# Graph attention layer on a sparse adjacency: two sorted groups of row tiles become three, and lists go to their sorted places by matrix products

**Profile.** One profiled execution on the slowest core, in us unless ns is written; L12 is line 12 of the kernel. 1 busy time (PEld: TensorE's weight loads), 2 busy tenths in 40 slices (PEclk: granted clock), 3 DMA queues, 4 the chain that ended last, 5 costly groups with the idle time before them and its releaser, 6 DMA issues. The chain is left out here.

```text
span 710.7 us, 8067 instructions
## 1 busy us (share of the span) xinstructions
PE 479.7 (67%) x2222; PEld 370.5 (52%) x2222; DVE 449.2 (63%) x1117; ACT 321.6 (45%) x673; POOL 368.7 (52%) x390
## 2 busy tenths in 40 slices
PE   3899869833324533157999608579689897799991
PEld 1565445522213322035788507557577785678881
DVE  7355555573327898987779307899687984971112
ACT  1543344342245653372455306445355563566552
POOL 6311111127577444282787677488788788412213
PEclk9999999976655876668899958879999998999996
DMA  7999999999999989862520536145645346000001
GB/s 252 368 393 393 361 399 385 405 363 386 318 352 411 398 333 345 317 229 68 168 59 7 172 98 188 45 126 170 197 135 152 119 141 193 24 15 16 24 15 47
DMA packets 56431, 152.53 MB, mean 215 GB/s; under 512 B 14479, under 2 KB 30351, under 8 KB 48192
## 3 DMA queue, kind: packets, MB, share of 16 engines
q1 hardware_dynamic: 36656, 96.54, 36.1%
q0 software_dynamic: 19728, 55.44, 24.7%
HBM read 137.68 MB, written 21.27 MB: 224 GB/s over the span
## 5 line engine op out<-in xcount | busy, mean ns | idle before, releaser
L514 POOL DMA_INDIRECT ring<-rec_scratch,rec x157 | 182.7, 1164 | 47.9 <-issue 47.3
L572 ACT ACTIVATE adj_b_sb<-adj_i_sb 128x2048 bf16<-128x2048 int32 x64 | 122.1, 1908 | 149.9 <-DMA adj_i_sb<-in_adj 140.3
L1159 PE MATMUL bank<-w_sb,uT 128*128 128x256 f32 x512 | 127.4, 406 | 4.2 <-ACT uT L646 4.1
L1146 PE MATMUL bank<-h1T,w_sb 128*128 128x256 f32 x512 | 123.9, 394 | 8.0 <-ACT uT L646 8.0
L1077 PE MATMUL bank<-adj_b_sb,bit_diag 128*128 128x256 bf16 x512 | 82.4, 331 | 55.7 <-DVE adj_b_sb L755 39.5
L1159 PEld LDWEIGHTS bank<-w_sb,uT 128*128 128x128 f32 x512 | 102.4, 205 | 22.0 <-ACT uT L646 7.3
L1146 PEld LDWEIGHTS bank<-h1T,w_sb 128*128 128x128 f32 x512 | 99.3, 198 | 25.8 <-issue 12.1
L1077 PEld LDWEIGHTS bank<-adj_b_sb,bit_diag 128*128 128x128 bf16 x512 | 59.0, 118 | 77.7 <-issue 34.8
L510 POOL DMA_INDIRECT ring<-rec_scratch,rec x32 | 50.4, 1575 | 79.4 <-issue 68.3
L646 ACT ACTIVATE uT<-bank,b_sb 128x256 f32<-128x256 f32 x128 | 58.2, 475 | 59.5 <-PE bank L1146 59.4
L1120 PE MATMUL bank<-ident,ctx 128*128 128x128 f32 x64 | 15.3, 327 | 94.4 <-DVE ctx L920 94.4
(11 more groups left out here) (121 smaller groups left out, 670.9 us busy)
## 6 DMA issues: line engine op xcount, KB each, us to landing
adj_i_sb<-in_adj SPq DMA_DIRECT2D x64, 1024.0 KB, 9.1
rec_scratch<-y_sb SPq DMA_DIRECT2D x12, 512.0 KB, 8.4
rec_scratch<-uT SPq DMA_DIRECT2D x10, 512.0 KB, 8.0
rec_scratch<-ring SPq DMA_DIRECT2D x10, 512.0 KB, 7.1
ring<-in_xT SPq DMA_DIRECT2D x32, 128.0 KB, 7.8
ring<-rec_scratch,rec POOLq DMA_INDIRECT x189, 4.4
y_sb<-in_x SPq DMA_DIRECT2D x12, 128.0 KB, 6.8
uT<-in_x SPq DMA_DIRECT2D x10, 128.0 KB, 7.5
```

The source lines that it names most:

```text
L514: pool.indirect_dma_start(ring[:, u + 2 + i, :], None, kv_rows, bass.IndirectOffsetOnAxis(rec[:, s, i:i + 1], 0), bounds_check=2 * N - 1, ...
L572: nc.scalar.activation(adj_b_sb[:, t % 2, half * HALF:(half + 1) * HALF], adj_i_sb[:, i % AB, :], ACT.Square, accum_out=row_sum[:, t, half ...
L1146: ins = nc.tensor.matmul(ff1_ps_at(u, f), w1_sb[:, k, f * P:(f + 1) * P], h1T[:, k, :], start=k == 0, stop=k == KD - 1)
L1159: nc.tensor.matmul(ff2_bank(u, i)[:, 0:D], uT[:, f, i * P:(i + 1) * P], w2_sb[:, f, :], start=f == 0, stop=False)
```

**Old kernel.**

- time, median of 3 runs: 713.56 us (713.16 to 714.68)
- profiled execution: its time / its span: 712.54 / 710.7 us
- busy: PE / DVE / ACT / POOL: 479.7 / 449.2 / 321.6 / 368.7 us
- first and last list write of GpSimd: 160.8 and 387.0 us
- first gather issued: 186.0 us
- last cast of adjacency starts: 316.5 us
- first ReLU of the feed-forward: 325.6 us
- bytes moved by DMA: 152.5 MB, 215 GB/s on average

**Task.**

```python
mask = adj.astype(jnp.float32) + jnp.eye(n, dtype=jnp.float32)
q = (h @ Wq.T + bq).reshape(n, 8, 32)      # k and v alike
scores = jnp.einsum('nhd,mhd->hnm', q, k) / jnp.sqrt(32)
scores = jnp.where(mask[None, :, :] == 0, -1e9, scores)
attn = jax.nn.softmax(scores, axis=-1)
ctx = jnp.einsum('hnm,mhd->nhd', attn, v).reshape(n, 256)
h1 = _layer_norm(h + ctx @ Wo.T + bo, ln1_g, ln1_b)
ff = jax.nn.relu(h1 @ W1.T + b1) @ W2.T + b2     # 256 -> 1024 -> 256
return _layer_norm(h1 + ff, ln2_g, ln2_b)
```

**Patch.**

- Three groups of 10, 10 and 12 tiles are sorted, not two of 14 and 18. Their slots come to 172, not 157.
- The lists no longer pass through memory. From each row's rank VectorE makes a 0/1 matrix of its place in a tile (`to_place`) and copies of its list masked by its tile (`to_tile`), TensorE multiplies the two and sums over the tiles, and VectorE copies the sorted lists out of PSUM (`turns`, `turn_lists`, `take_lists`).
- Two tiles are listed ahead of the pipeline, not four. The other 20 are cast and packed in halves in steps 0 to 13 (`CASTS`), 4 halves a step at first, then 2 or 3.
- The second group is sorted in steps 4 and 5, the third in steps 13 to 16. PSUM banks and waits are set accordingly; the squares of the second norm go to a buffer in SBUF and no longer to the PSUM bank.

```diff
-    FIRST, SIZE = (0, 14), (14, 18)
+    FIRST, SIZE = (0, 10, 20), (10, 10, 12)
...
-    SLOTS = ((16, 7, 6, 6, 5, 5, 4, 4, 4, 3, 3, 3, 2, 2),
-             (16, 8, 7, 6, 6, 5, 5, 5, 4, 4, 4, 3, 3, 3, 3, 2, 2, 1))
-    ORDER = ((9, 12, 2, 6, 0, 7, 3, 13, 10, 8, 4, 11, 5, 1),
-             (17, 15, 0, 8, 2, 3, 9, 11, 5, 6, 10, 7, 12, 4, 1, 16, 13, 14))
+    SLOTS = ((16, 7, 6, 5, 5, 4, 4, 3, 3, 2),
+             (16, 7, 6, 5, 5, 4, 4, 3, 3, 2),
+             (16, 7, 6, 6, 5, 4, 4, 4, 3, 3, 2, 2))
+    ORDER = ((9, 8, 6, 7, 2, 5, 1, 3, 4, 0),
+             (6, 3, 9, 8, 0, 7, 4, 1, 5, 2),
+             (3, 5, 10, 9, 7, 4, 11, 0, 2, 1, 6, 8))
...
-    RU = 41
+    LISTED = (0, 6, 17)
+    RU = 42
...
-        step = max(n - 4, min(n - 2, ring_after[n] + 1), 0 if n < TG else (T - TG - 4) // 2 + 4)
+        free = ring_after[n] + 1
+        step = max(n - 4, min(n - 2, free + (free >= 4 and free % 2 == 0)), LISTED[group_of[n]])
...
+    BB = 5
...
-    AHEAD = 4
...
-    SORT = (T - TG - AHEAD) // 2 + 1
-    LISTS_OUT = {SORT + 2: range(0, 9), SORT + 3: range(9, 18)}
+    FLAG_STEP = 20
+    FF_STEP = 7
+    CASTS = (4,) * 4 + (3, 2, 3, 3, 2, 3, 2, 3, 3)
...
-    def pair_cast(n):
-        return TG + AHEAD + 2 * n if 0 <= n < (T - TG - AHEAD) // 2 else None
+    first_cast = [2 * (TG + AHEAD) + sum(CASTS[:n]) for n in range(len(CASTS) + 1)]
+    assert first_cast[-1] == 2 * T
+    pack_step = {i: 1 + n for n in range(len(CASTS)) for i in range(first_cast[n], first_cast[n + 1])}
+    list_step = {t: pack_step[2 * t + 3] for t in range(TG + AHEAD, T, 2)}
+    sort_step = {list_step[FIRST[g] + SIZE[g] - 2]: g for g in range(1, NG)}
...
+    LATE_UNIT = next(u for u in range(NU) if 2 * u + 8 >= max(sort_step) + 3)
+    def halves_cast(n):
+        return range(first_cast[n], first_cast[n + 1]) if n < len(CASTS) else range(0)
+    def packed_in(n):
+        return [i for i in pack_step if pack_step[i] == n]
+    def packed_late(i):
+        return list_step.get((i // 4 - 1) * 2) == pack_step[i]
+    def cleared_in(n):
+        return [i // 2 for i in packed_in(n) if i % 2 == i // 2 * P // HALF]
+    def listed_in(n):
+        return [t for t in list_step if list_step[t] == n]
...
-    list_dram = [nc.dram_tensor(f"list_scratch{g}", [SIZE[g] * P, REC], u32, kind="Internal").ap() for g in range(NG)]
...
         def words_ps(t):
             if t < TG:
                 return bank[4 + t % 4][:, 0:B]
-            return bank[4 + t // 2 % 2][:, t % 2 * B:(t % 2 + 1) * B]
+            pair = (t - TG) // 2
+            return bank[4 + pair % 2 if t < TG + AHEAD else 5][:, t % 2 * B:(t % 2 + 1) * B]
...
         def ff2_bank(u, k):
-            return bank[4 + k] if u else bank[4]
+            return bank[5] if k and u >= LATE_UNIT else bank[4]
...
         def sort_bank(g):
-            return (bank[2][:, :], bank[3]) if g == 0 else (bank[5][:, 508:512], bank[5])
+            at, to = ((3, 1), (3, 1), (5, 5))[g]
+            return bank[at][:, 508:512], bank[at][:, 0:NCOL[g]], bank[to][:, 0:SIZE[g] * REC]
...
-            def lists_load(g):
-                sp.wait_ge(lists_out, (FIRST[g] + SIZE[g]) * 16)
-                sp.dma_start(rec[:, FIRST[g]:FIRST[g] + SIZE[g], :], list_dram[g].rearrange("(p s) w -> p s w", p=P))\
-                  .then_inc(lists_in[g], 16)
...
-            lists_load(0)
...
-            def list_out(g, t):
-                pool.wait_ge(rank_ready, g + 1)
-                pool.indirect_dma_start(list_dram[g], bass.IndirectOffsetOnAxis(rank_u[:, FIRST[g] + t:FIRST[g] + t + 1], 0),
-                                        rec_list[:, t, :], None, bounds_check=SIZE[g] * P - 1,
...
         def _(act):
-            def cast(t):
-                for half in range(2):
-                    i = 2 * t + half
-                    act.wait_ge(adj_in[i % AB], i // AB * 16 + 16)
-                    wait(act, words_ready, t - 1)
-                    nc.scalar.activation(adj_b_sb[:, t % 2, half * HALF:(half + 1) * HALF], adj_i_sb[:, i % AB, :], ACT.Square,
-                                         accum_out=row_sum[:, t, half:half + 1]).then_inc(adj_cast, 1)
-            for t in range(TG + AHEAD):
-                cast(t)
+            def cast(i):
+                t, half = divmod(i, 2)
+                act.wait_ge(adj_in[i % AB], i // AB * 16 + 16)
+                wait(act, half_packed, i - BB + 1)
+                nc.scalar.activation(adj_b_sb[:, i % BB, :], adj_i_sb[:, i % AB, :], ACT.Square,
+                                     accum_out=row_sum[:, t, half:half + 1]).then_inc(adj_cast, 1)
...
                 act.wait_ge(y_ready, u * UNIT + k + 1)
-                nc.scalar.activation(ff2_bank(u, k)[:, 0:D], y_sb[:, u % YB, k, :], ACT.Square, scale=-float(D),
+                nc.scalar.activation(square_junk, y_sb[:, u % YB, k, :], ACT.Square, scale=-float(D),
                                      bias=sums[:, (u + 3) % 4, at:at + 1],
...
+                if n < FF_STEP:
+                    for i in halves_cast(n):
+                        cast(i)
...
-                if (t := pair_cast(n)) is not None:
-                    cast(t)
+                if n >= FF_STEP:
+                    for i in halves_cast(n)[0:2]:
+                        cast(i)
...
-                if (t := pair_cast(n)) is not None:
-                    cast(t + 1)
+                if n >= FF_STEP:
+                    for i in halves_cast(n)[2:]:
+                        cast(i)
...
+                link(nc.vector.tensor_tensor(placed[:, 0:NCOL[g]], in_class[:, 0:NCOL[g]], sort_bank(g)[1], ALU.mult))
                 link(nc.vector.tensor_reduce(rank[:, 0:z], placed[:, 0:NCOL[g]].rearrange("p (c t) -> p t c", c=CLASSES),
                                              AX.X, ALU.add))
                 link(nc.vector.tensor_copy(rank_i[:, 0:z], rank[:, 0:z]))
-                mark(nc.vector.tensor_scalar(rank_p[:, 0:z], rank_i[:, 0:z], P - 1, None, ALU.bitwise_and))
-                link(nc.vector.tensor_scalar(rank_s[:, 0:z], rank_i[:, 0:z], 7, None, ALU.arith_shift_right))
-                nc.vector.scalar_tensor_tensor(rank_u[:, FIRST[g]:FIRST[g] + z], rank_p[:, 0:z], float(z), rank_s[:, 0:z],
-                                               ALU.mult, ALU.add).then_inc(rank_ready, 1)
+                mark(nc.vector.tensor_scalar(rank_p[:, 0, 0:z], rank_i[:, 0:z], P - 1, None, ALU.bitwise_and))
+                link(nc.vector.tensor_scalar(rank_p[:, 1, 0:z], rank_i[:, 0:z], 7, None, ALU.arith_shift_right))
+                link(nc.vector.tensor_copy(place_of[:, :, 0:z], rank_p[:, :, 0:z]))
+                link(nc.vector.tensor_tensor(in_tile[:, 0:z, 0:z], slot_no[:, 0:z].unsqueeze(1).to_broadcast([P, z, z]),
+                                             place_of[:, 1, 0:z].unsqueeze(2).to_broadcast([P, z, z]), ALU.is_equal))
+            def turns(g):
+                z = SIZE[g]
+                if g == 0:
+                    dve.wait_ge(ring_cleared, 1)
+                if g == 2:
+                    dve.wait_ge(adj_cast, 2 * T)
+                nc.vector.tensor_tensor(to_place[g], place_no[:, :].unsqueeze(1).to_broadcast([P, z, P]),
+                                        place_of[:, 0, 0:z].unsqueeze(2).to_broadcast([P, z, P]), ALU.is_equal)\
+                    .then_inc(turned_to, 1)
+                nc.vector.tensor_tensor(to_tile[g], rec_list[:, 0:z, :].unsqueeze(2).to_broadcast([P, z, z, REC]),
+                                        in_tile[:, 0:z, 0:z].unsqueeze(3).to_broadcast([P, z, z, REC]), ALU.mult)\
+                    .then_inc(turned_to, 1)
+            def take_lists(g):
+                z = SIZE[g]
+                dve.wait_ge(turned, g + 1)
+                nc.vector.tensor_copy(rec[:, FIRST[g]:FIRST[g] + z, :].rearrange("p s w -> p (s w)"), sort_bank(g)[2])\
+                    .then_inc(rec_made, 1)
             def hold(g):
                 z = SIZE[g]
                 t0, t1 = FIRST[g], FIRST[g] + z
-                dve.wait_ge(lists_in[g], 16)
-                link(nc.vector.tensor_tensor(held_to[:, t0:t1, :], slot_no[:, :].unsqueeze(1).to_broadcast([P, z, S]),
+                dve.wait_ge(rec_made, g + 1)
+                link(nc.vector.tensor_tensor(held_to[:, t0:t1, :], slot_no[:, 0:S].unsqueeze(1).to_broadcast([P, z, S]),
                                              rec[:, t0:t1, S + 1:S + 2].to_broadcast([P, z, S]), ALU.is_lt))
                 nc.vector.tensor_scalar(held_to[:, t0:t1, :], held_to[:, t0:t1, :], 2 * BIG, -BIG, ALU.mult,
                                         ALU.add).then_inc(held_ready, 1)
...
             rank_rows(0)
+            turns(0)
+            take_lists(0)
             for t in range(TG, TG + AHEAD, 2):
                 clear_diagonal(t)
...
                     first_sum(n - 3)
-                if (t := pair_cast(n - 1)) is not None:
+                if (g := sort_step.get(n - 3)) is not None and n - 2 >= FF_STEP:
+                    take_lists(g)
+                    hold(g)
```

(169 more changed lines are left out.)

21 lines of the change are left out of this document (9 added, 12 removed).

**After the run.** New time over old: 0.963, so faster.

| | before | changed |
|---|---|---|
| time, median | 713.36 us | 686.01 us |
| ratio of the times | | 0.963 (95% interval 0.958 to 0.968) |
| span of the profiled execution | 710.7 us | 684.1 us |
| first gather / first scoring of a row tile | 186.0 / 197.2 us | 152.0 / 161.4 us |
| first ReLU of the feed-forward | 325.6 us | 271.7 us |

A forecast was written before the change was run, and what follows sets the result against it. Transfers were to set the pace up to the first sort, then mostly a chain of VectorE work and gathers, with a TensorE tail. 713.6 - 39 - 27 + 28 = 676 us, range 650 to 702.

The forecast's parts named there:

- An earlier start: Before the first gather: waiting for 10 tiles, not 14, and replacing the lists' memory round trip start gathers 39 us earlier.
- The second pause: At the second sort: lists come without 32 POOL writes, made while earlier rows are queued; the pause shrinks by 27 us.
- List building is only moved in between rows: In the row pipeline: list building only changes place, with no time priced; adjacency packing on TensorE costs little while VectorE leads.
- 15 more slots: In VectorE's main row steps: 172 slots, not 157, at 1.1 us a slot give back 16 us.
- Comparisons of three sorts: On VectorE at the sorts: the wide comparisons, estimated by their element counts, give back 12 us.
- The other side: In 13 steps: casts and packs on ScalarE and TensorE stall the feed-forward some 5 us each, 720 us; slower 0.06.
- the products for 17 us: Before the first gather: a 25 us round trip of lists through memory becomes 8 us of on-chip work, 17 us saved.
- the groups for 22 us: Before the first sort: it waits for 10 tiles, not 14, so 8.4 MB less at 385 GB/s, 22 us.

**Why the prediction held, and which of its terms were off.**

Forecast were 676 us (650 to 702) from 713.6, measured 686.0: direction and range held, but of 38 us gain forecast only 27 came. The main cause of the gain: the row work starts 36 us earlier (first scoring at 161.4 us instead of 197.2), and the pause of 40.0 us between row tiles 13 and 14, where the kernel before waits for its second sort, becomes 14.6 us. The start is earlier because 12 tiles are listed ahead of it and not 18, and both are shorter because each small group's lists are sorted by a few products, at the later sorts while rows are queued. The main cause of the loss against it: list building that used to be done before the rows now stands between them on VectorE (10.6 us of it ahead of tile 13), and 15 more slots. Start and pause together gave 61 us, forecast were 66; given back were 35 us, forecast were 28.

- **An earlier start, forecast 39 us.** The first gather came 34 us earlier (186.0 to 152.0). The rank is there 19.2 us earlier (its conversion to integers starts at 140.0 instead of 159.2 us; 4 tiles less to load were priced at 22), and from there to the first gather it takes 12.0 us instead of 26.8, so 14.8 are saved and not 17. The products alone took 6.0 us, with the granted clock at 0.55 in that stretch, so nearly all at the lower level, 1.2 GHz, after TensorE had worked 1.2 of the 16.4 us ahead of them:

```profile
144.51 6.02 PE L1179 MATMUL bank<-ring 128*128 128x180 f32 x20 [5.34 <-DVE ring L886]
```

The first scoring moved by 36 us, and not by the gathers alone: VectorE ends the list building ahead at 161.2 us, with two tiles ahead instead of four, and scores tile 0 at once. With the lists through memory and all else as changed it scored tile 0 at 173.3 us, so 12 us of the 36 hang on the products.

- **The second pause, forecast 27 us.** Right: 25.4 us less from tile 13 to 14, and at its own last sort the changed kernel has VectorE busy 40.7 of 45.0 us. It takes both halves of the change. With three groups kept and the lists sent through memory again, the kernel took 1.011 of the time of before, 34 us more than the changed one, because GpSimd's writes and the reload stand before the gathers: at the third sort no gather started for 22 us, and tiles 17 and 18 were scored 32.8 us apart instead of 13.9. With products but still two groups, the pause was 25.1 us.

- **"List building is only moved in between rows", forecast nothing.** This step failed. The change loads and lists 12 tiles ahead of the rows where the kernel before has 18, so the building for 6 tiles moved into the row pipeline, four tiles of it ahead of the scoring of tile 13. From the scoring of tile 0 to that of tile 13 the time grew from 188.8 to 207.3 us, by 18.5, and VectorE's work from 149.2 to 169.6, by 20.4, while its idle time stayed (39.6 and 37.8 us). List building is 10.6 of the 20.4 us, the scores and sums of 66 slots instead of 63 are 5.3, the comparison and masked copy of the second sort, which the forecast had priced, 3.5. With 21.4 us of VectorE work added to five list buildings the stretch from tile 7 to 14 grew by 19.7 us; with 20.6 us of packing added on TensorE it grew by 6.2. So VectorE leads there, and what is put on it is paid nearly in full. The forecast held that leadership for the reason why the moved work costs little; that holds for the packing on TensorE, at less than a third of its length (TensorE's busy time grew by only 12.5 us there, since its other work ran at a higher granted clock, 0.91 instead of 0.88), and is the very reason why VectorE's part is dear.

- **15 more slots, forecast 16 us.** The stretch from tile 14 to 31, with 16 slots more (100 instead of 84), grew by 18.0 us, in which are 4.6 us of VectorE for the third sort's comparison and masked copy. With 15 slots taken out of this stretch (16 in all) it shrank by 23.9 us, and the time by 20 us. That is 1.3 to 1.6 us a slot instead of 1.1: a slot is 1.1 us of VectorE and a gather of 1.3 us on GpSimd. That the two queues wait for each other is the likely reason for the rest; no run separated it.

- **Comparisons of three sorts, forecast 12 us by element counts.** The comparisons and masked copies took 11.6 us together (1.5 + 2.0, 1.5 + 2.0 and 1.8 + 2.9). Right.

- **The other side, casts and packs that stall the feed-forward, 720 us.** Not so: the packing added on TensorE cost 6 us there, and the first ReLU of the feed-forward came 54 us earlier. Its price was not worked out either: 5 us in each of 13 steps on 676 us would be 741 us, not 720.

- **What the forecast did not see: its terms do not add.** It took the products for 17 us and the groups for 22 us, each by itself. Measured, the two groups of before with products took 1.0055 of the time of before, three groups without products 1.011, both together 0.963. In the two groups of before the products of 14 tiles brought the first gather 10 us forward and tile 0's scoring not at all (198.1 against 197.2 us), since VectorE lists four tiles first and got their packed words 5 us later; at the second sort they cost the 15 us that they save. Three groups without products pay GpSimd's writes in the middle of the gathers. Of what was measured only three groups with products gain. How much of that is the size of the groups, and how much the two tiles listed ahead instead of four, no run separates.

**What to carry to other kernels.**

Moving work from before a pipeline into it is cheap only on engines that wait there: cut both traces at the same work items, read the busy time of every engine in that stretch, and price moved work on the leading engine in full. When two parts of a change act on the same queues, price the pair, for each can be worth nothing alone. And ask of a round trip through memory what runs beside it before its length is booked as a gain.

**What the runs showed of the hardware.**

A gather issued by GpSimd took far longer while VectorE ran a long operation with two inputs. Changed kernel, timelines of GpSimd and VectorE:

```profile
409.19 1.01 POOL L548 DMA_INDIRECT ring<-rec_scratch,rec  x1 [0.30 <-issue]
410.50 4.78 POOL L548 DMA_INDIRECT ring<-rec_scratch,rec  x1 [0.30 <-issue]
```

```profile
409.71 4.69 DVE L970 TENSOR_TENSOR ring<-ring,weight 128x4352 f32<-128x4352 f32 x1
414.44 2.29 DVE L974 TENSOR_TENSOR ring<-ring 128x2048 f32<-128x2048 f32 x1
```

The gather that began inside the 4.69 us of VectorE took 4.78 us, and the one ahead of it 1.01. An operation of VectorE as long, but with one input, did not do it; the first gather here runs beside a product, the next two beside a sum:

```profile
295.91 5.34 POOL L548 DMA_INDIRECT ring<-rec_scratch,rec  x1 [0.31 <-issue]
301.55 0.99 POOL L548 DMA_INDIRECT ring<-rec_scratch,rec  x1 [0.30 <-issue]
302.85 1.00 POOL L548 DMA_INDIRECT ring<-rec_scratch,rec  x1 [0.30 <-issue]
```

```profile
295.68 4.69 DVE L950 TENSOR_TENSOR ring<-ring 128x4352 f32<-128x4352 f32 x1 [2.69 <-DMA ring<-rec_scratch,rec]
300.41 4.69 DVE L951 TENSOR_REDUCE score<-ring 128x136 f32<-128x4352 f32 x1
```

Of the 204 gathers of the changed kernel 39 took over 1.5 us, and each of them overlapped at least 0.7 us of an operation of VectorE with two inputs in SBUF; of the 60 that overlapped none the longest took 1.19 us. In all, the busy time of the gathers of neighbour rows rose from 182.7 us for 157 to 219.3 for 172, and a tile of 16 slots, of which the change has three instead of two, makes the longest such operations. With one slot less in this tile (the run that took late slots out) the operation took 4.43 us and the gather beside it 4.49. What the delays cost the kernel in time, no run shows. The Trainium skill, page "SBUF — State Buffer", section "SBUF: two separate sides", says that VectorE and GpSimd share one pair of ports as an exclusive lock, held for a whole instruction, also for a VectorE operation with two SBUF inputs against a GpSimd operation that reads SBUF. By that rule, the trace agrees: the gather, which reads its row numbers from SBUF, ended 0.9 us after the VectorE operation, when the next one had just begun.
